# A binary convolution in five passes over two planes of signs, with the two experts' units interleaved over the partitions

## What was changed

The convolution's last row of taps is packed anew. xs gets a second plane, in which the other image half lies two rows higher and one column to the left of its place in the first plane (one row higher, same column), so that one pass over this plane covers taps 6 and 7; tap 8 takes a pass of its own. So there are five passes, and each of the four transfers from sg writes both planes.

The hidden units of an even and an odd expert now alternate over the partitions. The fetch of cbc takes four transfers, each to every second partition. The loads of w2 and b1 go to every second partition too, and w1 is loaded as it is and interleaved by one copy on VectorE. To make room for the second plane, five tiles that only the first pass uses lie within cbc.

```diff
-PASSES = 6
+PASSES = 5
+WIDE = W + 2
+PLANE = (H + 2) * WIDE
...
-        xs = sb("xs", [128, 2, 2, H + 2, W + 2], BF16)
+        xs = sb("xs", [128, 2, 2, 2, H + 2, W + 2], BF16)
...
+        early = cbc[:, :, :, :, :].rearrange("p b m i n -> p (b m i n)")
+        stats = early[:, 0:TOTAL * 6].rearrange("p (g s) -> p g s", s=6)
...
 # the loads of the weights
-                for a, z, odd, f in HIDDEN:
-                    sp.dma_start(w1s[rows, :].rearrange("k (m p) -> k m p", m=EP)[:, :, a:z],
-                                 w1.rearrange("(m e) k f -> e k m f", e=2)[odd, :, :, f:f + z - a]).then_inc(loaded, 16)
+                sp.dma_start(w1_f[rows, :].rearrange("k (e f) -> k e f", e=NE),
+                             w1.rearrange("e k f -> k e f")).then_inc(loaded, 16)
...
-            for a, z, odd, f in HIDDEN:
-                sp.dma_start(w2s[a:z, :, :],
-                             w2.rearrange("(m e) f d -> e f m d", e=2)[odd, f:f + z - a, :, :]).then_inc(loaded, 16)
+            for odd in range(2):
+                sp.dma_start(w2s[odd:128:2, :, :],
+                             w2.rearrange("(m e) f d -> e f m d", e=2)[odd, :, :, :]).then_inc(loaded, 16)
...
 # shift: signs to xs
-                    for half, row in ((rows, ROWS * k + 1), (other, ROWS * k)):
-                        sp.dma_start(xs[half, p.r, i, row:row + ROWS, :], sg[rows, b, :, :]).then_inc(shifted[b], 16)
+                    above = xs[other, p.r, i, 0, ROWS * k:ROWS * (k + 1), :].rearrange("p r c -> p (r c)")
+                    both = bass.AP(above.tensor, above.offset, [above.ap[0], [PLANE + WIDE - 1, 2], [1, ROWS * WIDE]])
+                    for dst in (both, xs[rows, p.r, i, :, ROWS * k + 1:ROWS * (k + 1) + 1, :].rearrange(
+                            "p a r c -> p a (r c)")):
+                        sp.dma_start(dst, sg[rows, b, :, :].rearrange("p r c -> p (r c)").unsqueeze(1).broadcast_to(
+                            [C, 2, ROWS * WIDE])).then_inc(shifted[b], 16)
...
 # get_rows: the fetch of cbc
                 for q in range(2):
-                    for a, z, odd, _ in HIDDEN:
-                        sp.dma_start(cbc[a:z, b, 2 * q:2 * q + 2, :, :].rearrange("p m i n -> p (m i n)"),
-                                     rows_of[odd, q:q + 1, :].broadcast_to([z - a, EP * CH])).then_inc(c_got[b][q], 16)
+                    for odd in range(2):
+                        sp.dma_start(cbc[odd:128:2, b, 2 * q:2 * q + 2, :, :].rearrange("p m i n -> p (m i n)"),
+                                     rows_of[odd, q:q + 1, :].broadcast_to([C, EP * CH])).then_inc(c_got[b][q], 16)
...
 # conv
                 for t in range(PASSES):
-                    dy, dx = 2 * (t // 3), t % 3
+                    plane, dy, dx = ((0, 0, 0), (0, 0, 1), (0, 0, 2), (1, 2, 0), (0, 2, 2))[t]
                     for i in range(2):
                         mm = pe.matmul(y_b[i * C:(i + 1) * C, :CH].rearrange("p (r c) -> p r c", c=W), cw_pass[:, i, t, :],
-                                       xs[:, p.r, i, ROWS * k + dy:ROWS * k + dy + ROWS, dx:dx + W],
+                                       xs[:, p.r, i, plane, ROWS * k + dy:ROWS * k + dy + ROWS, dx:dx + W],
                                        start=(t == 0), stop=(t == PASSES - 1))
...
 # the interleaving of w1, on VectorE
+                own(nc.vector.tensor_copy(w1s[:, :].rearrange("k (m f e) -> k m e f", m=EP, e=2),
+                                          w1_f.rearrange("k (m e f) -> k m e f", m=EP, e=2)))
```

More of the change, by code:

```diff
@@ L84 @@
 XLOAD, VLOAD = CONV + 4, SIGN + 3
-HIDDEN = ((32, 96, 0, 0), (0, 32, 1, 0), (96, 128, 1, 32))
 BOX_SLOT = (NCH - 1 - (MAG - 1)) % NCH + 1
@@ L203, in metaformer_block @@
         spread = sb("spread", [KP, QUAD + 2 * 128], BF16)
-        p1_pick = sb("p1_pick", [P1_ROWS, NQ, 128], BF16)
         rank = sb("rank", [TP, NT * 2, NE])
@@ L212, in metaformer_block @@
         b2s = sb("b2s", [KP, 2, 2, C], BF16)
-        cw_sign = sb("cw_sign", [C, TAPS, 2, C], BF16)
         cw_pass = sb("cw_pass", [128, 2, PASSES, C], BF16)
@@ L216, in metaformer_block @@
         GAMMA, BNBETA, CB, ALPHA, ALPHAB, MU, DEV, VARC, RS, TMP, SCL, SFT = range(12)
-        stats = sb("stats", [128, TOTAL, 6])
         mv = sb("mv", [128, 2])
@@ L234, in metaformer_block @@
         ob = sb("ob", [128, 2, CH])
+        early = cbc[:, :, :, :, :].rearrange("p b m i n -> p (b m i n)")
+        stats = early[:, 0:TOTAL * 6].rearrange("p (g s) -> p g s", s=6)
+        p1_pick = early[0:P1_ROWS, 1024:1280].bitcast(BF16).rearrange("p (q n) -> p q n", q=NQ)
+        pct = early[0:P1_ROWS, 1280:1728].bitcast(BF16).rearrange("p (a n) -> p a n", a=2)
+        cw_sign = early[0:C, 1792:2368].bitcast(BF16).rearrange("p (t d o) -> p t d o", t=TAPS, d=2)
+        pcs = early[0:TP, 2560:2560 + NT * P1_ROWS].bitcast(BF16).rearrange("p (a t r) -> p a t r", a=2, t=NT)
         p_stat = yr
@@ L249, in metaformer_block @@
         prl = sb("prl", [TP, 2 * NT * NQ])
-        pcs = sb("pcs", [TP, 2, NT, P1_ROWS], BF16)
-        pct = sb("pct", [P1_ROWS, 2, CH], BF16)
         mt = sb("mt", [TP, 2, NTP + 2, 2])
@@ L270, in metaformer_block @@
         R_PICK, B_PICK = QUAD, QUAD + 2 * C
+        w1_f = staged[:, 2560:2560 + NE * C]
         spread_f = staged[0:KP, 1024:1024 + QUAD + 2 * 128]
@@ L289, in metaformer_block @@
         misc_bf = misc_b[:, :].bitcast(BF16)
-        x2_b = xs[:, 0, :, :, :].rearrange("p i r c -> p (i r c)").bitcast(F32)[:, 0:PIX]
+        x2_b = xs[:, 0, :, :, :, :].rearrange("p i a r c -> p (i a r c)").bitcast(F32)[:, 0:PIX]
         stat_t = misc_b[0:TP, 0:NT * STAT].rearrange("p (t r) -> p t r", t=NT)
@@ L330, in metaformer_block @@
         waited = sem("waited")
-        N_LOADS = 5 + 2 * (1 + 3 + 1 + 3) + 6
+        N_LOADS = 5 + 2 * (1 + 1 + 1 + 3) + 4
         def passed(eng):
@@ L435, in _ @@
                         sp.dma_start(par[rows, c:c + 1], src.rearrange("(c a) -> c a", a=1)).then_inc(loaded, 16)
-            for a, z, odd, f in HIDDEN:
-                sp.dma_start(w2s[a:z, :, :],
-                             w2.rearrange("(m e) f d -> e f m d", e=2)[odd, f:f + z - a, :, :]).then_inc(loaded, 16)
+            for odd in range(2):
+                sp.dma_start(w2s[odd:128:2, :, :],
+                             w2.rearrange("(m e) f d -> e f m d", e=2)[odd, :, :, :]).then_inc(loaded, 16)
                 with nc.allow_non_contiguous_dma("a few hundred single values, once"):
-                    sp.dma_start(b1s[a:z, :],
-                                 b1.rearrange("(m e) f -> e f m", e=2)[odd, f:f + z - a, :]).then_inc(loaded, 16)
+                    sp.dma_start(b1s[odd:128:2, :],
+                                 b1.rearrange("(m e) f -> e f m", e=2)[odd, :, :]).then_inc(loaded, 16)
             p1_step(Pair(0, 0))
@@ L492, in put_rows @@
                 passed(sp)
-                wait(sp, c_got[b][0], 48 * nth)
+                wait(sp, c_got[b][0], 32 * nth)
                 passed(sp)
-                wait(sp, c_got[b][1], 48 * nth)
+                wait(sp, c_got[b][1], 32 * nth)
                 passed(sp)
@@ L571, in p1_var_turn @@
                 if p.first() and a == 1:
-                    pe.wait_ge(taps_ready, 6)
+                    pe.wait_ge(taps_ready, 10)
                 to_pixels(bank[6 + a], p_stat[0:QUAD * len(P1_GROUP[a]), a, :]).then_inc(p_var_t, 1)
@@ L942, in _ @@
             nc.vector.memset(c15[:], 1.5)
-            nc.vector.memset(pcs[:], 0.0)
+            nc.vector.memset(pcs, 0.0)
             nc.vector.memset(cw_pass[:], 0.0)
@@ L979, in prepare @@
                     taps = misc_bf[rows, 0:TAPS * C].rearrange("i (t o) -> i t o", t=TAPS)
-                    for dst, first in ((cw_pass[rows, d, 0:3, :], 0), (cw_pass[rows, d, 3:6, :], 6),
-                                       (cw_pass[rows, 1 - d, 0:3, :], 3)):
-                        nc.vector.tensor_copy(dst, taps[:, first:first + 3, :]).then_inc(taps_ready, 1)
+                    for dst, src in ((cw_pass[rows, d, 0:3, :], taps[:, 0:3, :]),
+                                     (cw_pass[rows, 1 - d, 0:3, :], taps[:, 3:6, :]),
+                                     (cw_pass[rows, d, 3, :], taps[:, 6, :]),
+                                     (cw_pass[rows, 1 - d, 3, :], taps[:, 7, :]),
+                                     (cw_pass[rows, d, 4, :], taps[:, 8, :])):
+                        nc.vector.tensor_copy(dst, src).then_inc(taps_ready, 1)
             def rsqrt(y, ti, z, v, sem, value):
@@ L1075, in _ @@
             nc.vector.bn_aggr(mv[:], stats[:].rearrange("p g s -> p (g s)")).then_inc(bn_dve, 1)
-            signs_of = xs[:, :, :, :, :].rearrange("p a i r c -> p (a i) r c")
+            signs_of = xs[:, :, :, :, :, :].rearrange("p b i a r c -> p (b i a) r c")
             for edge in (signs_of[:, :, 0:1, :], signs_of[:, :, H:H + 2, :], signs_of[:, :, 1:H, 0:W + 2:W + 1]):
@@ L1185, in weigh @@
                 if m % 2 == 0:
```

(2 more changed lines are left out.)

## The program it belongs to

```python
def ln_c(v):                        # over channels
    return (v - mean(v, 1)) / sqrt(var(v, 1) + 1e-6)

def conv(x, gamma, beta, W, b):
    xn = batch_norm(x) * gamma + beta          # over images and pixels, eps 1e-4
    m = mean(abs(xn), axis=1)
    y = conv3x3(sign(xn), sign(W)) + b
    return relu(y * box3x3_mean(m) * mean(abs(W), (1, 2, 3)))

def moe(t):                         # 8 experts, the best 2 of them, D = 64
    p = softmax(t @ router_w.T)
    rw, re = top_k(p, 2); rw = rw / rw.sum(-1)
    combine = scatter(rw, re)
    return t + sum(combine[:, e] * (gelu(t @ w1[e] + b1[e]) @ w2[e] + b2[e]) for e in range(8))

x = x + conv(ln_c(x), ...)
t = tokens(x)
t = t + moe(layernorm(t))
```

## The kernel as it stood

| what | value |
|---|---|
| median of three runs | 1595.82 us |
| profiled execution | 1594.44 us |
| its span | 1592.5 us |
| TensorE matmuls busy | 1493.7 us (94%) |
| VectorE busy | 1364.9 us (86%) |
| ScalarE busy | 1043.4 us (66%) |
| GpSimd busy | 671.1 us (42%) |
| HBM traffic | 213 GB/s over the span |

### Profiler output for the unedited kernel

The page is one execution under the profiler, slowest core; times in us unless marked ns, Lnnn a source line. Parts: engine busy times, 40 slices in busy tenths (PEclk is TensorE's granted clock), DMA queues, the critical chain, the costliest instruction groups (busy, mean ns, idle before and its releaser), DMA issues.

```text
span 1592.5 us, 35244 instructions
## 1 busy us (share of the span) xinstructions
PE 1493.7 (94%) x9461; PEld 592.8 (37%) x9461; DVE 1364.9 (86%) x4535; ACT 1043.4 (66%) x1663; POOL 671.1 (42%) x2180
## 2 busy tenths in 40 slices
PE   5888847779999999999999999999999999999997
PEld 2333312324343333433343433343434343433332
DVE  2888870589999999999999999999999999999995
ACT  4777725657676766767676766676766676655554
POOL 1444520654444444444444444444444444444410
PEclk8999965979999999999999999999999999999999
DMA  5888845468888888898888888898888888766776
GB/s 148 263 278 276 272 150 151 125 167 248 249 251 249 246 248 246 245 256 249 248 248 246 254 240 249 247 254 243 255 241 242 252 255 234 223 199 198 203 197 193
DMA packets 165442, 367.67 MB, mean 231 GB/s; under 512 B 33552, under 2 KB 136320, under 8 KB 165248
## 3 DMA queue, kind: packets, MB, share of 16 engines
q1 hardware_dynamic: 164128, 364.63, 78.9%
q10 hardware_dynamic: 1120, 0.80, 0.2%
HBM read 284.11 MB, written 54.59 MB: 213 GB/s over the span
## 4 chain that ended last, share of the span: by engine, by line
PE 77%; DVE 6%; issue 5%; POOL 5%; DMA 3%; SPq 3%; ACT 1%; POOLq 0%; DVEq 0%; ACTq 0%
PE z L755 22%; PE bank L769 21%; PE bank L682 8%; PE bank L521 5%; PE bank L719 5%; PE bank L536 4%; PE bank L528 3%; DMA c_scratch<-stat 3%; PE bank L766 2%; PE z L521 2%; PE bank L738 1%; POOL rtz L1342 1%; POOL rtz L1343 1%; SPq L509 1%; POOL rtz L1341 1%
## 5 line engine op out<-in xcount | busy, mean ns | idle before, releaser
L915 ACT ACTIVATE z<-z,b1s 128x896 f32<-128x896 f32 x448 | 421.3, 977 | 99.6 <-PE z L755 99.4
L1188 DVE TENSOR_TENSOR hs<-z,cbc 128x896 f32<-128x896 f32 x448 | 466.0, 1082 | 15.2 <-issue 8.4
L755 PE MATMUL z<-u,w1s 64*128 64x448 f32 x1792 | 401.5, 565 | 6.5 <-DVE hs L1188 6.3
L769 PE MATMUL bank<-hs,w2s 128*64 128x448 f32 x1792 | 403.4, 551 | 0.0
L755 PEld LDWEIGHTS z<-u,w1s 64*128 64x128 f32 x1792 | 153.6, 186 | 196.2 <-issue 118.1
L1380 POOL COPY cs<-cs 112x192 bf16<-112x192 bf16 x112 | 38.8, 347 | 372.5 <-DVE cs L1268 372.5
L895 ACT ACTIVATE stat<-bank 128x448 f32<-128x448 f32 x109 | 59.2, 543 | 182.1 <-PE bank L521 182.1
L769 PEld LDWEIGHTS bank<-hs,w2s 128*64 128x64 f32 x1792 | 107.5, 135 | 154.2 <-issue 127.1
L1341 POOL TENSOR_TENSOR rtz<-rt 112x8 f32<-112x8 f32 x336 | 66.8, 199 | 212.9 <-DVE rt L1169 195.3
L682 PE MATMUL bank<-xs,cw_pass 128*64 128x448 bf16 x1344 | 151.3, 361 | 0.0
L1388 POOL TENSOR_TENSOR x1t<-yr,xin 128x448 f32<-128x448 f32 x112 | 127.4, 1138 | 42.9 <-POOL rt L1344 29.4
(11 more groups left out here) (150 smaller groups left out, 2582.3 us busy)
## 6 DMA issues: line engine op xcount, KB each, us to landing
cbc<-c_scratch SPq DMA_DIRECT2D x224, 448.0 KB, 4.8
cbc<-c_scratch SPq DMA_DIRECT2D x448, 224.0 KB, 5.8
xin<-in_x_dram SPq DMA_DIRECT2D x168, 224.0 KB, 6.0
xs<-sg SPq DMA_DIRECT2D x448, 58.0 KB, 3.7
vt<-v_scratch SPq DMA_DIRECT2D x112, 224.0 KB, 6.9
out_dram<-ob SPq DMA_DIRECT2D x112, 224.0 KB, 5.7
v_scratch<-x1t SPq DMA_DIRECT2D x77, 224.0 KB, 3.0
xs<-in_x_dram SPq DMA_DIRECT2D x56, 224.0 KB, 3.8
```

The source lines that it names most:

```text
L755: pe.matmul(bank[2 * (m % 2) + i][:, :CH], w1s[rows, m * 128:(m + 1) * 128], u[rows, k, :], start=True, stop=True).then_inc(z_ps, 1)
L769: mm = pe.matmul(rows[i], w2s[:, m, :], hs[:, m, i, :], start=False, stop=(m == EP - 1))
L915: nc.scalar.activation(hidden, hidden, ACT.Gelu, bias=b1s[:, m:m + 1]).then_inc(h_done, 1)
L1188: nc.vector.tensor_tensor(hs[:, m, :, :], z[:, 2 * (m % 2):2 * (m % 2) + 2, 0:CH], cbc[:, b, m, :, :], ALU.mult).then_inc(s_done, 1)
```

## Forecast, written ahead of the run

TensorE was taken to bound the second pass; 0.18 us saved in each of 112 chunks made 20 us, with nothing counted for the start, the turn or the hidden DMA. It predicted 1576 us, range 1567 to 1602 us.

## Measured

The edit saved 1.5% of the run time.

The kernel after takes 1571.28 us (median of 4 runs, 1570.52 to 1571.95) against 1595.68 us before (median of 4 runs): a ratio of 0.985, with a 95% interval from 0.9831 to 0.9869. So it is 1.5% faster.

A forecast was written before the change was run, and what follows sets the result against it.

The forecast's parts named there:

- TensorE alone sets the pace: Second pass: two convolution matmuls fewer save 0.22 us a chunk, counted as 0.18, or 20 us over 112 chunks.
- some leak to VectorE: Second pass: VectorE is close behind TensorE, so of 0.22 us saved a chunk only 0.18 us is counted.
- The second plane's transfers cost by the byte: Transfers sg to xs: 0.24 MB more a chunk at the same cost per byte, hidden by their long lead.
- The fetch's interleaved partitions have no price: Fetch of cbc: same bytes in two issues fewer; its interleaved partitions are given no price.
- the forecast of a 95% share: Second pass: DMA engines' busy share rises from 86.2% to about 95% of the shorter chunk.
- The start and the turn between the passes count for nothing: Start and turn between passes: fewer issues, one more copy, more edges to zero; a few us, counted as nothing.
- The way to the other side: Second pass: short rows cost by count, DMA needs 11.5 us a chunk, about 1628 us; chance of slower 0.17.

The follow-up runs named there:

- cut across: Kernel after with the odd expert's two fetches a chunk cut into four, each to every fourth partition over all 128: 1571.46 us, ratio 0.9844 to before.

## Afterwards

### Why the prediction was right, and where a step of it was wrong

The main cause of the gain is the one foreseen: TensorE sets the pace of the second pass, and it has two matmuls less in each of 112 chunks. The chunk fell from 11.17 to 10.98 us, and with one pass of the six simply left out of the kernel before, nothing else changed, the time fell from 1594.12 to 1578.11 us, by 16.0 us. Most of the rest, 5.5 us, comes from the last chunks, where VectorE no longer waits for the fetch of the experts' weights. And the kernel can keep the 16 us only because this fetch, now in four transfers to every second partition and no longer in six to blocks of adjacent ones, became cheaper for the DMA engines: with the two planes of signs and the old fetch the kernel took 1597.61 us, 0.3% more than before (ratio 1.0033, 1.0007 to 1.0059). Neither was foreseen, so in part the forecast came out by luck.

Below, DMA time is the share of the span for which the DMA queue's packets keep the 16 engines busy, times the span.

- **TensorE alone sets the pace, at 0.18 us a chunk after some leak to VectorE, 20 us in all.** Right in the mechanism. The steady part of the second pass, 101 chunks, is 17.4 us shorter, 0.17 us a chunk. VectorE took up none of it in a way that shows: TensorE's weight loads waited 8.5 us for its product in 200 us, against 9.4 us before.
- **The second plane's transfers cost by the byte, 0.84 us a chunk, and stay hidden.** Hidden they are, and the size is met: with the alternating units, but one plane and six passes, the DMA engines are busy for 8.22 us a chunk (0.736 x 11.17), with two planes for 9.04 us (0.823 x 10.98), which is 0.82 us more. But the estimate took the 9.63 us a chunk of the old fetch. At 8.22 us the added 0.24 MB on 2.76 MB would make 0.71 us by bytes, so the plane cost some 15% more than its bytes in this stretch, and 40% more over the whole kernel (112 us of DMA time against 80). Two misses cancel. That the transfers stay hidden is a matter of the fetch: with the old one the same plane adds 177 us of DMA time (1256 to 1433 us), VectorE waits for the fetch 32 times between 400 and 1400 us, and the gain is gone.
- **The fetch's interleaved partitions have no price.** This is the step that failed. The same bytes in transfers to every second partition take 158 us less of the DMA engines' time with one plane (1256 to 1098 us) and 223 us less with two (1433 to 1210 us). The forecast of a 95% share was therefore wrong: measured was 82.3%. With the two planes and the old fetch it was 98.2%, above the 95% as well.
- **What makes the fetch cheap is how far over the partitions each transfer reaches.** This was in no step of the forecast. Cutting half of the new fetch so that its parts lie in partitions 0 to 63 or 64 to 127, still in steps of two, gave 1600.8 us at a share of 96.5%; cutting the same half so that each part reaches over all 128 gave 1571.46 us at 82.4%. Four transfers to blocks of 64 adjacent partitions gave 1707.39 us at 102.4%. The Trainium skill, "SBUF — State Buffer", section "Door 1: The DMA port swizzle", states that partitions 0 to 63 are reached through 8 of the 16 ports that DMA uses and 64 to 127 through the other 8. By that rule a step of two over all partitions reaches all 16, the block 32 to 96 too, and the blocks 0 to 32 and 96 to 128 reach 8 each: the old fetch moved half of its bytes in transfers that reach 8 ports. The DMA times with two planes agree with that: 1433 us with the old fetch and 1428 us with the new one cut in halves, in both of which half of the bytes are so confined, 1582 us with all of them confined, and 1210 and 1203 us with none. No run here shows the ports themselves.
- **The start and the turn between the passes count for nothing.** Nearly so: the first product comes 0.8 us earlier, at 346.3 us. Two kernels whose start is the same as that of the kernel after, those in which half of the fetch is cut in two, have it at 346.4 and 347.5 us, so this is within the scatter.
- **Nothing was said of the end.** There the fetch is on the path: the last three chunks waited 3.20, 4.05 and 3.89 us for it before, and no product waits for it after. That is 5.5 us. It makes most of the difference between the forecast of 1576 us and the 1571.28 us measured. In the kernel before with one pass left out the last three chunks still waited 3.61, 4.05 and 4.09 us. With half of the new fetch cut so that it is six transfers, each still over all partitions, they did not wait for it, so the reach and not the number of issues frees the tail. In the profiled executions the span falls by 23.1 us, made up of 17.4 us in the steady part, 5.5 us in the tail and 0.2 us at the two ends; the medians differ by 24.4 us because the profiled execution of the kernel before is 1.2 us below its median.
- **The way to the other side was that short rows cost by count and the DMA engines become the limit.** The limit is real and was close: it is what stopped the kernel with the planes and the old fetch. Its reason is in the main another one. The rows are nearly as many after (188,608 packets over the kernel) as in that kernel (192,800), and there the plane's rows cost 112 us of DMA time, where the number of packets would make 197 us and the bytes 80. It is the fetch's half-wide transfers that use up the room.

### What to carry to other kernels

When DMA is at 85% of the time and a change adds traffic, look first at how the large transfers lie on the partitions: here transfers that stayed within one half of them took more of the engines' time than the same bytes spread over all, and letting two groups of rows alternate over all 128 partitions, with the weights laid out to match, gave back 158 us of the DMA engines' time in this kernel. Cutting a transfer in two did no harm here as long as each part still spanned the partitions. Judge such a change in the tail too, where a latency that the steady part hides is on the path: 5.5 of the 23.1 us came from there.

### What was not expected of the hardware

- The DMA engines' busy time depends strongly on the destination partitions for equal bytes and nearly equal packets: 1210 us with a step of two, 1428 us with half of the fetch confined to halves, 1582 us with all of it so, all with two planes. The busy share even passes 100% there (102.4%), so it can't be pure moving of bytes; that it holds waiting as well is an inference.
- The second plane's destination begins at an odd bf16 element for half of its rows, two bytes off any alignment of four. The plane costs 0.82 us a chunk, against 0.71 us by bytes at the same kernel's rate. Whether the rest comes from the short rows or from the odd start is not shown: no run moves the one without the other.
- A kernel at a DMA share of 0.98 to 1.00 scatters: 1591.44 to 1628.16 us and 1592.45 to 1614.8 us in ten runs each. Kernels at 0.74 and 0.83 stay within 2.1 us in four runs each, and the kernel before, at 0.87, within 6.9 us in thirteen.
- Six transfers cut across landed sooner (4.1 and 4.5 us) than the four of the kernel after (5.4 us), at the same time and share. The reason stays open.
